# A fused attention and FFN kernel: the root of the softmax bound on GpSimd, and the product after the output's tanh queued later, with a buffer of its own

**Profile.** One profiled execution on the slowest core, in us unless ns is written; L12 is line 12 of the kernel. 1 busy time (PEld: TensorE's weight loads), 2 busy tenths in 40 slices (PEclk: granted clock), 3 DMA queues, 4 the chain that ended last, 5 costly groups with the idle time before them and its releaser, 6 DMA issues.

```text
span 1431.5 us, 44899 instructions; the slowest of 8 cores (1425.5 to 1431.5 us)
## 1 busy us (share of the span) xinstructions
PE 1351.5 (94%) x18064; PEld 821.1 (57%) x18064; DVE 689.8 (48%) x1325; ACT 1200.9 (84%) x1254; POOL 203.2 (14%) x355
## 2 busy tenths in 40 slices
PE   2699999999999999999999999999999999999997
PEld 2466565565655656556556556555555655555553
DVE  3677786677764655535334325333423243333234
ACT  3666678777879797997997996999899999999993
POOL 2322121212212221101001211000002020000010
PEclk9999999999999999999999999999999999999999
DMA  9835474476948661321321532222135132212031
GB/s 235 154 99 147 114 177 128 120 182 164 239 121 234 159 219 54 134 70 45 132 94 57 160 105 86 80 72 73 47 110 163 46 115 79 78 66 75 2 112 52
DMA packets 64762, 164.68 MB, mean 115 GB/s; under 512 B 7728, under 2 KB 15152, under 8 KB 64560
## 3 DMA queue, kind: packets, MB, share of 16 engines
q1 hardware_dynamic: 52272, 131.26, 27.8%
q0 software_dynamic: 12288, 30.54, 11.7%
HBM read 151.42 MB, written 33.55 MB: 129 GB/s over the span
## 4 chain that ended last, share of the span: by engine, by line
PE 84%; ACT 4%; DVE 4%; issue 3%; DMA 2%; POOL 1%; DVEq 0%; ACTq 0%; POOLq 0%; SPq 0%
PE ps L236 82%; ACT p_sb L963 3%; PE ps L247 2%; DMA wc_sb<-wc 2%; POOL p_dg L971 1%; ACT p_dg L963 1%; DMA xt<-xb 1%; DVE bnd L576 0%; DVE st L387 0%; DVE st L390 0%; DVE acc_sb L868 0%; DVE p_dg L971 0%; ACT xnT L476 0%; ACT t_sb L866 0%; DVE acc_sb L876 0%
## 5 line engine op out<-in xcount | busy, mean ns | idle before, releaser
L963 ACT ACTIVATE p_sb<-ps,nbias 128x1024 bf16<-128x1024 f32 x1024 | 1068.2, 1119 | 129.9 <-PE ps L236 128.3
L236 PEld LDWEIGHTS ps<-vaug,p_sb 128*128 128x128 bf16 x8192 | 314.3, 97 | 151.7 <-issue 75.6
L236 PE MATMUL ps<-own_f,wgu_sb 128*128 128x512 bf16 x1536 | 386.5, 380 | 1.6 <-issue 0.4
L236 PE MATMUL ps<-vaug,p_sb 128*128 128x65 bf16 x8192 | 362.3, 193 | 13.8 <-ACT p_sb L963 6.4
L236 PE MATMUL ps<-qT,kT 64*128 64x256 bf16 (+1 forms) x4352 | 329.2, 269 | 5.9 <-ACT p_sb L963 3.5
L236 PEld LDWEIGHTS ps<-qT,kT 64*128 64x128 bf16 x4352 | 164.9, 94 | 136.5 <-issue 105.6
L236 PEld LDWEIGHTS ps<-own_f,wgu_sb 128*128 128x128 bf16 x1536 | 128.3, 98 | 130.6 <-issue 23.5
L236 PE MATMUL ps<-wdr,h_sb 128*128 128x512 bf16 x768 | 196.4, 380 | 0.0
L714 DVE COPY g_sb<-ps 128x512 f32<-128x512 f32 x96 | 66.2, 689 | 169.0 <-PE ps L236 168.8
L236 PEld LDWEIGHTS ps<-wdr,h_sb 128*128 128x128 bf16 x768 | 61.7, 97 | 65.2 <-issue 17.1
L716 ACT ACTIVATE t_sb<-g_sb 128x512 f32<-128x512 f32 x96 | 60.6, 632 | 36.8 <-DVE g_sb L714 31.8
(11 more groups left out here) (102 smaller groups left out, 1023.0 us busy)
## 6 DMA issues: line engine op xcount, KB each, us to landing
wgu_sb<-wgub SPq DMA_DIRECT2D x72, 512.0 KB, 3.3
xt<-xb SPq DMA_DIRECT2D x57, 512.0 KB, 6.1
wdr<-wdb SPq DMA_DIRECT2D x72, 256.0 KB, 4.0
wgu_sb<-wgu POOLq DMA_DIRECT2D x24, 512.0 KB, 7.0
wgub<-wgu_sb SPq DMA_DIRECT2D x24, 512.0 KB, 6.2
out<-acc_sb POOLq DMA_DIRECT2D x27, 256.0 KB, 4.1
wdr<-wd POOLq DMA_DIRECT2D x24, 256.0 KB, 8.5
wdb<-wdr SPq DMA_DIRECT2D x24, 256.0 KB, 5.8
```

Of the source, the lines that this page charges most:

```text
L236: return p.op("tensor", lambda e: e.matmul(out, lhsT, rhs, start=start, stop=stop, skip_group_check=shared), waits, "pe" if tok else None, ...
L963: ex = A(cost, lambda en, dst=dst, src=src, bias=bias: en.activation(dst, src, AF.Exp, bias=bias, scale=0.125), [mm, p_prior(u)[1], bias_t ...
```

**Old kernel.**

- median of 3 runs: 1435.1 us (1435.0 to 1436.31)
- profiled execution, its own time: 1433.0 us
- its span on the slowest core: 1431.5 us
- PE busy: 1351.5 us (94%)
- ACT busy: 1200.9 us (84%)
- DVE busy: 689.8 us (48%)
- POOL busy: 203.2 us (14%)

**Task.**

```python
# x: (2, 8192, 1024); 16 heads of 64, one shared key/value head
xn = layernorm(x)                                   # eps 1e-5, no affine
latent = xn @ Wc_down                               # 1024 -> 512
q  = (latent @ Wq_up).reshape(B, T, 16, 64)
kv = latent @ Wkv_up                                # k and v, 64 each
att = softmax(causal(einsum('bthd,bsd->bhts', q, k) / 8))
s = einsum('bhts,bsd->bthd', att, v).reshape(B, T, 1024) @ Wc_proj
h = silu(xn @ wg.T) * (xn @ wu.T)                   # hidden 3072, weights int / 127
g = silu(h @ wd.T)
x = x + s * g
```

**Modification.** The six small operations of the root move from VectorE to GpSimd from slot 2 on (with a minus sign carried along and no fused two-input form). In `down_end` the tanh writes a buffer of its own, `t2_sb`, and is queued before the fetch conditions; the product that reads it is queued by a later step, whose condition is the tanh's modelled end. `t2_busy` lets one `down_end` at a time through. The ring of output weights `wdr` goes from 10 places to 9, which makes the room for `t2_sb`.

```diff
--- before.py
+++ after.py
@@ -34,7 +34,7 @@
 NBLK = NG // 4
 XR = 4
 WR = 3
-DR = 10
+DR = 9
 PR = 7
 NPASS = 4
 LB = NG - 4
@@ -189,6 +189,7 @@
     wgu = sbuf("wgu_sb", [128, WR, 2, DK, 128], BF16)
     wdr = sbuf("wdr", [128, DR, 2, 512], BF16)
     t_sb = sbuf("t_sb", [128, 512], F32)
+    t2_sb = sbuf("t2_sb", [128, 512], F32)
     g_sb = sbuf("g_sb", [128, 2, 512], F32)
     acc_sb = sbuf("acc_sb", [128, 4, 512], F32)
     s_in = sbuf("s_in", [128, 2, 512], BF16)
@@ -588,15 +589,24 @@
             a = V(265, lambda en: en.tensor_tensor(pr, q2[:, :, 0], q2[:, :, 1], ALU.max), [red])
             a = V(265, lambda en: en.tensor_scalar(pr, pr, kmx[:, e + 1:e + 2], 1.0 / 128.0,
                                                    ALU.mult, ALU.mult), [a, kmx_tok[e]])
-            a = V(265, lambda en: en.tensor_single_scalar(
-                y.bitcast(I32), pr.bitcast(I32), 1, ALU.arith_shift_right), [a])
-            a = V(265, lambda en: en.tensor_scalar(y.bitcast(I32), y.bitcast(I32), MAGIC, -1,
-                                                   ALU.subtract, ALU.mult), [a])
-            a = V(265, lambda en: en.tensor_tensor(t, y, y, ALU.mult), [a])
-            a = V(265, lambda en: en.scalar_tensor_tensor(t, t, -0.5, pr, ALU.mult, ALU.mult), [a])
-            a = V(265, lambda en: en.scalar_tensor_tensor(y, t, 1.5, y, ALU.add, ALU.mult), [a])
-            a = V(265, lambda en: en.scalar_tensor_tensor(nbias[:, par, :], y, -1.0, pr, ALU.mult, ALU.mult),
-                  [a, qT_free[par]])
+            if e < 2:
+                a = V(265, lambda en: en.tensor_single_scalar(
+                    y.bitcast(I32), pr.bitcast(I32), 1, ALU.arith_shift_right), [a])
+                a = V(265, lambda en: en.tensor_scalar(y.bitcast(I32), y.bitcast(I32), MAGIC, -1,
+                                                       ALU.subtract, ALU.mult), [a])
+                a = V(265, lambda en: en.tensor_tensor(t, y, y, ALU.mult), [a])
+                a = V(265, lambda en: en.scalar_tensor_tensor(t, t, -0.5, pr, ALU.mult, ALU.mult), [a])
+                a = V(265, lambda en: en.scalar_tensor_tensor(y, t, 1.5, y, ALU.add, ALU.mult), [a])
+                a = V(265, lambda en: en.scalar_tensor_tensor(nbias[:, par, :], y, -1.0, pr, ALU.mult, ALU.mult),
+                      [a, qT_free[par]])
+            else:
+                yi, nb = y.bitcast(I32), nbias[:, par, :]
+                a = P(230, lambda en: en.tensor_scalar(yi, pr.bitcast(I32), -0.5, float(MAGIC), ALU.mult, ALU.add), [a])
+                a = P(230, lambda en: en.tensor_tensor(t, y, y, ALU.mult), [a])
+                a = P(230, lambda en: en.tensor_tensor(t, t, pr, ALU.mult), [a])
+                a = P(230, lambda en: en.tensor_scalar(t, t, 0.5, -1.5, ALU.mult, ALU.add), [a])
+                a = P(230, lambda en: en.tensor_tensor(t, t, y, ALU.mult), [a])
+                a = P(230, lambda en: en.tensor_tensor(nb, t, pr, ALU.mult), [a, qT_free[par]])
             bias_tok[e] = a
             bnd_free[par] = a
 
@@ -650,6 +660,8 @@
         own_f_tok = {0: None}
         g_free = [None, None]
         t_free = [None]
+        t2_free = [None]
+        t2_busy = [False]
         acc_free = [None] * 4
         acc_open = [False] * 4
         s_spill = {}
@@ -849,6 +861,11 @@
                 acc_open[tt] = True
                 fetch(e, nh)
             yield lambda: 0.0
+            sm = av if bd is None else bank(bd)
+            yield lambda: INF if t2_busy[0] else 0.0
+            t2_busy[0] = True
+            t2 = A(480, lambda en: en.activation(t2_sb[:, :], sm, AF.Tanh, scale=SCALE3), [acc, t2_free[0]])
+            yield lambda: ready(t2)
 
             if e < LB and (e, nh) not in fetched:
                 yield lambda: 0.0 if (e, nh) in s_spill and not held[r] else INF
@@ -862,12 +879,11 @@
                 cols = slice(nh * 512, (nh + 1) * 512)
                 part, res = s_last[:, e - LB, cols], xo_last[:, e - LB, cols]
                 t_part, t_res = s_spill.get((e, nh)), xo_last_tok[e - LB]
-            sm = av if bd is None else bank(bd)
-            t2 = A(480, lambda en: en.activation(t_sb[:, :], sm, AF.Tanh, scale=SCALE3), [acc, t_free[0]])
             dst = av if direct else keep[:, e - (NG - 2), nh * 512:(nh + 1) * 512]
-            t_free[0] = u1 = V(690, lambda en: en.scalar_tensor_tensor(
-                dst, t_sb[:, :], 1.0, sm, ALU.add, ALU.mult),
+            t2_free[0] = u1 = V(690, lambda en: en.scalar_tensor_tensor(
+                dst, t2_sb[:, :], 1.0, sm, ALU.add, ALU.mult),
                 [t2, None if direct else own_f_free[0], acc_free[tt] if bd is not None else None])
+            t2_busy[0] = False
             acc_free[tt] = u1
             if bd is not None:
                 give(bd, [u1])
```

**Outcome.** The edit hardly moved the run time (-0.38%).

The changed kernel takes 1429.8 us, median of 6 runs (1426.6 to 1430.8), against 1434.8 us (1432.7 to 1436.3) for the kernel before beside it: ratio 0.9962, 95% interval 0.9948 to 0.9976, or 5.0 us less. The profiled execution took 1430.45 us, with spans of the cores from 1419.9 to 1428.9 us (before: 1425.5 to 1431.5). The first four experiments are compared without the executions in which a pair of cores ran at a granted clock of about 0.97 or less, because five of the twenty of the kernel before that the recorded ratios use held such a pair (1447.6 to 1449.6 us, the others 1433.4 to 1439.0) and flatter whatever stands beside them: with them the ratios are 0.9962, 1.0192, 1.0041 and 1.0107, without them 0.9976, 1.0202, 1.0050 and 1.0100.

A forecast was written before the change was run, and what follows sets the result against it. TensorE was taken as the bound. Late product -1.5, own buffer -0.5, GpSimd's root +0.5, freed queue -0.5 and ring nothing sum to -2.0 us: 1433.1 us, range 1427.5 to 1438.5.

The forecast's parts named there:

- TensorE as the bound, with short waits to win: TensorE is busy 1351.5 of 1431.5 us; a better order can win only 80 us idle, in mostly short waits.
- The root's move: Six operations in 14 slots, some 14 us of VectorE's busy time, go to GpSimd: +0.5 us path, -0.5 us freed queue.
- the freed queue: VectorE's queue without the root's six operations of about 0.16 us in 14 slots: -0.5 us.
- The late product: Product after the output's tanh no longer blocks VectorE's queue: about 1.5 us back from 9.1 us of TensorE's waits.
- its own buffer: A separate buffer for the output's tanh: 0.5 us less, a guess.
- VectorE's 56.5 us of idle time in front of the products: VectorE idled before 31 products, some 1.8 us each, until ScalarE's tanh came; matters only where a queued eviction delays TensorE.
- GpSimd's slower root on the path: Root operations take about 0.22 us each on GpSimd and can sit behind a 1.9 us square: +0.5 us.
- The ring of nine: The ring of output weights loses one of ten places: put at nothing.
- The new order: The planner lays every order anew at build time, moving short waits a few us either way; most of the range.
- The risk that the prediction named on the slow side: Late products delay half-sum steps and late GpSimd roots stall slots' first scores: 4.4 us with a worse order, at 1439.5.

The follow-up runs named there:

- The first four experiments: Against the kernel before: root on GpSimd, old order, 0.9976; new order, old work, 1.0202; root alone planned anew, 1.0050; late product, own buffer, ring of nine planned anew, 1.0100.
- the tanh part alone: Kernel before with only the tanh's own buffer, late product and ring of nine, planned anew, root on VectorE: 1.0100 of before, 1449.7 us.

**Why the prediction was right in direction and named too little.**

**The measured cause.** The forecast was 2.0 us less, 1433.1, with a range of 1427.5 to 1438.5; measured were 5.0 us less, 1429.8. VectorE ran its queue strictly in order (in one place a copy that was ready stood 1.8 us behind a product that still waited), and copies out of PSUM that TensorE needed, its evictions, stood behind work that was either waiting or could run elsewhere. Moving only the six root operations per slot to GpSimd, with TensorE's and ScalarE's orders exactly those of before, took 0.9976 of the time before (0.9964 to 0.9988), 3.4 us of the whole change's 5.0. In the kernel before, TensorE has three waits on every core, 1.07, 1.43 and 1.42 us on core 3, for an eviction two operations behind the root; with the root on GpSimd none of the three is left.

The whole change comes out near that by another sum. Its new order shortens TensorE's waits for ScalarE's exponentials, from 10.2 to 6.4 us in the mean over the eight cores, but it leans on VectorE: with the old work in this order TensorE's waits for VectorE are 53.5 us where they were 25.8, and the kernel takes 1.0202 of the time before, 29 us more. The two reliefs take that back. In the changed kernel, putting the root back on VectorE with the order kept costs about 17 us, and putting only the product back behind its tanh costs about 14; with both reliefs the waits for VectorE are 25.7 us and the time is 0.9962. The net 5 us is what is left of these larger terms, and no share of it belongs to one part of the change alone. (The sums of waits come from one profiled execution of each kernel, and the list leaves out gaps of 0.15 us and less.)

**TensorE as the bound, with short waits to win: right.** It was argued that 80 us of idle time were all there was. The busy time stayed (1351.5 and 1352.4 us), and the mean span fell by 5.0 us.

**The root's move, put at nothing (+0.5 for GpSimd, -0.5 for the freed queue): the mis-sized term.** With the order of before it is worth 3.4 us (0.24%). The step that failed is how the wait list was read. The prediction took the waits that carry the bound's own name (1.5 and 1.2 us), and passed by those for the key maximum and for the FFN's `h_sb` (on core 3 2.5 and 1.7 us in all), of which 3.9 us stood behind the root. A wait is named for the last operation, the one that freed the bank. Who had kept that operation late stands in VectorE's own timeline: 1.8 us of root just ahead of the key maximum at 772 us, and a wait of 1.4 us on TensorE; without the root ahead of it there was none. The bound's own waits stayed (1.5 and 1.2 us with the root alone moved, 1.9 and 0.8 in the changed kernel), since they end before the root begins.

**The late product, put at -1.5 us with -0.5 for its own buffer: not settled for the old order, too small for the new one.** Only ten products let other work pass at all, yet undoing these costs 14 us, 1.4 us for each; in the mean over the cores TensorE's waits for the copy `yT` rise from 1.3 to 8.2 us and those for the softmax products from 3.8 to 7.1. VectorE's 56.5 us of idle time in front of the products was the wrong measure both ways: 44.3 us of it are still there in the faster kernel, and idle time with nothing ready behind it costs nothing, while in one place with the product early 2.37 us ahead of the copy for the projection make TensorE wait 2.1. The late product with the order of before, and the buffer alone, were not tried.

**GpSimd's slower root on the path: it did not show.** Its six operations are listed at 0.19 us each at the median, up to 0.77, and one root takes 2.2 us from start to end at the median and 3.4 at most on core 3, against 1.5 on VectorE. The bias comes from it in time all the same: no listed wait of TensorE or ScalarE names it as its releaser, on any core.

**The ring of nine, put at nothing: nothing speaks against it.** TensorE's waits for the output weights rose from 0.2 to 1.7 us in the mean over the cores (3.8 us in one wait on the slowest). But with the root alone moved and planned anew they are 1.6 us with a ring of ten, and with the tanh part alone 0.4 us with a ring of nine, so they go with the order rather than with the ring. The ring alone was not run.

**The new order, put at a few us either way: far too small, and this was the real risk.** The same work as in the root's move, planned anew with no other change, took 1.0050 in place of 0.9976, so 11 us through the order alone. The tanh part alone, planned anew, took 1.0100. The risk that the prediction named on the slow side (late products and roots held up on GpSimd, 1439.5 us) was neither the right mechanism nor large enough; with the same two ideas, either part alone came out slower, at about 1442 and 1450 us, both above the forecast range. That the pair came out at 1429.8 inside it was therefore in part luck: it rests on an order that happened to suit, which the prediction had no means to tell from the trace before. Why the planner lays better orders for the pair than for each part was not settled.

**What to carry to other kernels.**

When a queue in order holds evictions that the bounding engine waits for, read the queue's timeline just ahead of each such eviction; the wait's name tells who came last, not who made it late. Where a build-time planner lays the order, judge a change in two kernels, one with the order kept and one planned anew: here the moved work was worth 0.2 to 1.2% and the order between 0.7 and 2.0%, with the opposite sign. And keep the planner's booking true to the engine that does the work: with the root run on VectorE but booked on GpSimd, the order laid for VectorE time that was not free cost 17 us.

**What the runs showed of the hardware.**

A GpSimd operation on two elements per partition is listed at 0.19 us (in a chain one starts 0.34 us after the other, on VectorE 0.27), but some took 0.46 to 0.77. One such place of the changed kernel, core 3, VectorE's timeline and GpSimd's:

```profile
585.40 0.80 DVE L420 TENSOR_SCALAR xn<-xt,mv,rstd 128x1024 bf16<-128x1024 f32 x1
586.12 0.69 DVE L738 SCALAR_TENSOR_TENSOR g_sb<-t_sb,g_sb 128x512 f32<-128x512 f32 x1
...
585.13 0.20 POOL L606 TENSOR_TENSOR bnd<-bnd 128x2 f32<-128x2 f32 x1
585.49 0.77 POOL L607 TENSOR_SCALAR bnd<-bnd 128x2 f32<-128x2 f32 x1 [0.16 <-POOL bnd L606]
586.40 0.46 POOL L608 TENSOR_TENSOR bnd<-bnd 128x2 f32<-128x2 f32 x1
```

The operation that begins at 585.49 ends at 586.26, when VectorE's normalisation (SBUF to SBUF, 585.40 to 586.20) has ended; the next, at 586.40, ends at 586.86, just behind a VectorE product with two inputs from SBUF (to 586.81). The Trainium skill, "SBUF — State Buffer", section "SBUF: two separate sides", says that the two engines share a port pair as an exclusive lock that one holds for a whole instruction, among others a VectorE operation with two SBUF inputs against a GpSimd operation that reads SBUF. The second end in this trace agrees with that; the first looks the same, but the normalisation has one tensor input, and no run shows by which case of the rule it would hold the pair. Over the eight cores the changed kernel bears the rule out for two inputs: all 63 small GpSimd operations (two or four elements per partition) that began during the `g_sb` product, which reads SBUF twice, took 0.45 to 0.73 us and ended 0.05 to 0.08 us behind it, while of the 152 that began during the `h_sb` product, which reads SBUF and PSUM, none took over 0.20. Of 61 that began during a normalisation, 60 ended 0.05 us behind it. The price is small here: it stretches the root by about 0.9 us in such a place, and no listed wait of TensorE or ScalarE names it.
